# Constant matmuls on TensorE ahead of pieces for which the planned order expects it to wait

### Which function is being tuned?

```python
x = x + 0.5 * ffn(layernorm(x))
x = x + attention(layernorm(x))
x = x + 0.5 * ffn(layernorm(x))

def attention(x):          # 16 heads of 16 dims, 8 heads look back, 8 look ahead (ALiBi bias)
    scores = einsum("bhqd,bhkd->bhqk", q, k) / sqrt(16) + bias
    return einsum("bhqk,bhkd->bhqd", softmax(scores), v).reshape(B, S, D) @ Wf + bf

def ffn(x):                # 2 shared experts (hidden 128) and 16 routed ones (hidden 64), top 2
    out = sum(silu(x @ wg_s[n]) * (x @ wu_s[n]) @ wd_s[n] for n in range(2))
    weights, indices = top_k(softmax(x @ router_w), 2)      # weights then normalised
    for e in range(16):
        out += comb[:, e] * (silu(x @ wg_r[e]) * (x @ wu_r[e])) @ wd_r[e]
    return out
```

### What does the change do?

While the scheduler places a piece that takes a bank or a pair of banks on TensorE, it now compares the moment with two others: when TensorE finished its last piece, and when the earlier users of the bank had been read out. Where both lie at least 0.45 us (of assumed time) back, it notes a number of constant matmuls for that piece: the gap divided by 0.43 us, cut to an integer, at most 10. When the program is built, take and take_two emit that many matmuls (a 128x128 bf16 identity against 128x512 bf16 constants) into the piece's bank right after the bank wait. Nothing reads what they write; the piece's own first matmul starts the bank anew. So that they run before the data are there, every piece now waits for its bank first and for its data behind that. The order of the pieces, their banks and the other engines' lists stay as they were. The swaps left out below are of the same kind (logits, route, rank, gate and up, the three steps of an expert tile, qk, v, shift out, values, project).

```diff
--- before.py
+++ after.py
@@ -66,6 +66,9 @@
     return group_size(l, g) * S * 2 // RT + E - 1
 
 
+WARM_FROM, WARM_EACH, WARM_MOST = 0.45, 0.43, 10
+
+
 class Book:
 
     def __init__(self):
@@ -159,6 +162,7 @@
         self.size = {}
         self.order = {n: [] for n in NAMES}
         self.before, self.bank, self.index = {}, {}, {}
+        self.warm = {}
         self.known = set()
 
     def part(self, at, engine, cost, piece, needs=(), takes=(), lag=0.2):
@@ -246,6 +250,14 @@
                 (_, _, key, cost, lag, _, _), kind, got = best
                 heads[n][kind] += 1
                 self.order[n].append(key[0])
+                if n == "PE" and any(home[0] in ("bank", "banks") for home, _, _, _ in got):
+                    held = [("bank", home[1] + i) for home, _, _, _ in got for i in range(2 if home[0] == "banks" else 1)
+                            if home[0] in ("bank", "banks")]
+                    freed = [done[old][0] for home in held if home in tenant for old in tenant[home][1]]
+                    idle = now - max([free[n], *freed])
+                    if idle >= WARM_FROM:
+                        self.warm[next(who for home, _, who, _ in got if home[0] in ("bank", "banks"))] = min(
+                            WARM_MOST, int(idle / WARM_EACH))
                 for home, what, who, freed in got:
                     if home[0] == "banks":
                         self.bank[who] = home[1]
@@ -1005,6 +1017,12 @@
         def _(pe):
             tenant = {}
 
+            def warm(i, key):
+
+                for _ in range(plan.warm.get(key, 0)):
+                    pe.matmul(bank[i][:, :], ident_bf, cbf[:, 5 * P:7 * P].unsqueeze(1).broadcast_to((P, 2, 2 * P)),
+                              start=True, stop=True, skip_group_check=True)
+
             def take(key, freed, *freed_key):
 
                 i = plan.bank[key]
@@ -1012,6 +1030,7 @@
                     old, old_key = tenant[i]
                     pe.wait_ge(*old.at(*old_key))
                 tenant[i] = freed, freed_key
+                warm(i, key)
                 return bank[i]
 
             def take_two(key, freed, *freed_key):
@@ -1045,8 +1065,8 @@
                 if name == "transpose":
                     kind, l, b, d = of
                     src = xn[norm_buffer(kind, l, b)]
+                    ps = take(("xt", *of), act_lo, *of)
                     pe.wait_ge(*normal.at(kind, l, b, NT - 1))
-                    ps = take(("xt", *of), act_lo, *of)
                     for t in range(NT):
                         ins = pe.transpose(ps[:, P * t:P * t + P], src[:, t, P * d:P * d + P], ident32)
                     ins.then_inc(*xt_full.step(*of))
...
@@ -1117,8 +1137,8 @@
                 elif name == "tile transpose":
                     l, g, j = of
                     i = x_home(l, g, j)
+                    ps = take(("tx", *of), tx_out, *of)
                     pe.wait_ge(*tx_in[i].at(*of))
-                    ps = take(("tx", *of), tx_out, *of)
                     for d in range(ND):
                         for t in range(2):
                             ins = pe.transpose(ps[:, RT * d + P * t:RT * d + P * t + P],
...
@@ -1209,17 +1228,17 @@
                     ins.then_inc(*row_full.step(*of))
                 elif name == "shift out":
                     b, p = of
+                    ps = take(("shift", b, p), shift_out, b, p)
                     pe.wait_ge(*shift_step.at(b, p, 1))
-                    ps = take(("shift", b, p), shift_out, b, p)
                     pe.transpose(ps[0:2 * GH * NT, 0:P // 2].bitcast(BF16),
                                  shift[p % 2][:, :, :, :].rearrange("p a c n -> p (a c n)"), ident_bf
                                  ).then_inc(*shift_full.step(b, p))
                 elif name == "scores":
                     b, g, v = of
+                    both_u = 2 * v, 2 * v + 1
+                    two = take_two(("score", *of), exp_done, *of)
                     if v == 0:
                         pe.wait_ge(*shift_row[g % 2].at(b, g, 1))
-                    both_u = 2 * v, 2 * v + 1
-                    two = take_two(("score", *of), exp_done, *of)
                     for n in range(len(unit_tiles(g, 2 * v))):
                         for ps, u in zip(two, both_u):
                             hh, r = unit_tiles(g, u)[n]
@@ -1232,13 +1251,12 @@
                     ins.then_inc(*score_full.step(*of))
                 elif name == "values":
                     b, g, c = of
-
-                    pe.wait_ge(*masked.at(*of, c % 2))
                     if c == 0:
+                        take(("o", b, g), o_copied, b, g)
                         if g == 0:
                             for half in range(2):
                                 pe.wait_ge(*v_out.at(b, half))
-                        take(("o", b, g), o_copied, b, g)
+                    pe.wait_ge(*masked.at(*of, c % 2))
                     ps = psum("o", b, g)
...
```

More of the change, by code:

```diff
@@ L1056, in do @@
                         pe.wait_ge(*w_lo.at("route"))
+                    ps = take(("logits", l, b), logits_out, l, b)
                     act_ready("ffn", l, b)
-                    ps = take(("logits", l, b), logits_out, l, b)
                     xt = act_t[act_buffer("ffn", l, b)]
@@ L1066, in do @@
                     l, b = of
+                    ps = take(("route", l, b), route_step, l, b, "sum")
                     pe.wait_ge(*logits_out.at(l, b))
-                    ps = take(("route", l, b), route_step, l, b, "sum")
                     for t in range(NT):
@@ L1073, in do @@
                     l, b = of
+                    ps = take(("rank", l, b), place_step, l, b, "base")
                     pe.wait_ge(*route_step.at(l, b, "both"))
-                    ps = take(("rank", l, b), place_step, l, b, "base")
                     n = NT * E
@@ L1089, in do @@
                     l, b, j = of
+                    if name == "gate":
+                        w, full, freed = w_gate, gate_full, "g"
+                    else:
+                        w, full, freed = w_up, up_full, "u"
+                    ps = take(piece, h_step, *of, freed)
                     if (l, b, j) == (0, 0, 0):
@@ L1094, in do @@
                     xt = act_t[act_buffer("ffn", l, b)]
[L1095 to L1099, removed]
                     for d in range(ND):
@@ L1105, in do @@
                     l, b, half = of
+                    ps = take(("y", *of), x_new, "ffn", *of)
                     if half == 0:
@@ L1109, in do @@
                             pe.wait_ge(*h_lo.at(l, b, j))
-                    ps = take(("y", *of), x_new, "ffn", *of)
                     for i in range(2):
@@ L1128, in do @@
                     l, g, j = of
+                    ps = take(("tgu", *of), th_step, *of, "u")
                     pe.wait_ge(*tw_in[w_home(l, g, j)].at(*of))
                     pe.wait_ge(*tx_out.at(*of))
-                    ps = take(("tgu", *of), th_step, *of, "u")
                     weights, xt = t_w[w_home(l, g, j)], t_xt[index["t_xt", l, g, j]]
@@ L1142, in do @@
                     l, g, j = of
-                    pe.wait_ge(*th_step.at(*of, "u"))
                     weights, hidden = t_w[w_home(l, g, j)], t_h[index["t_h", l, g, j]]
                     halves = take_two(("ty", *of), ty_out, *of)
+                    pe.wait_ge(*th_step.at(*of, "u"))
                     for t in range(2):
@@ L1153, in do @@
                     b, m, w = of
+                    ps = take(piece, qk_step, *of)
                     if b == 0:
@@ L1157, in do @@
                     xt = act_t[act_buffer("att", 0, b)]
-                    ps = take(piece, qk_step, *of)
                     for d in range(ND):
@@ L1164, in do @@
                     b, half = of
+                    ps = take(piece, v_out, b, half)
                     if b == 0:
@@ L1167, in do @@
                     act_ready("att", 0, b)
-                    ps = take(piece, v_out, b, half)
                     token_product(ps, half, act_t[act_buffer("att", 0, b)], 2).then_inc(*v_full.step(*of))
@@ L1180, in do @@
                     b, g, v = of
+                    both_u = 2 * v, 2 * v + 1
+                    two = take_two(("row", *of), max_done, *of)
                     if g % 2 == 0 and v == 0:
@@ L1183, in do @@
                             pe.wait_ge(*scattered[w, g // 2].at(b, 2, 1))
-                    both_u = 2 * v, 2 * v + 1
-                    two = take_two(("row", *of), max_done, *of)
                     for n in range(len(unit_tiles(g, 2 * v))):
@@ L1254, in do @@
                     b, half = of
+                    ps = take(("proj", *of), x_new, "att", *of)
                     if half == 0:
@@ L1257, in do @@
                             pe.wait_ge(*o_ready.at(b, m))
-                    ps = take(("proj", *of), x_new, "att", *of)
                     for i in range(2):
```

### What did one profiled run look like?

How to read it: one execution, slowest core, us unless ns; L and a number is a source line. 1 busy time by engine, 2 the same in 40 slices (tenths; PEclk the granted TensorE clock), 3 DMA queues, 4 the chain that set the end, 5 groups by cost and what they waited for, 6 DMA issues and landing times.

```text
span 2076.5 us, 38761 instructions
## 1 busy us (share of the span) xinstructions
PE 1656.5 (80%) x13132; PEld 1142.2 (55%) x13132; DVE 1341.1 (65%) x3273; ACT 950.4 (46%) x1682; POOL 872.5 (42%) x935
## 2 busy tenths in 40 slices
PE   2768994888898998988887889898887777898481
PEld 2656773555665665654654556565555445565351
DVE  4783555878865656668778667665768865653432
ACT  2334552364554645544444455555554335464240
POOL 1671346563413232435434343333436646131724
PEclk8898997798999999977878999998998788899785
DMA  7367873655877768565468586666746885866994
GB/s 215 122 201 242 282 246 104 141 146 165 232 205 211 222 200 202 152 109 119 102 102 220 152 244 167 192 174 158 181 89 157 241 240 145 243 214 187 338 381 140
DMA packets 303675, 393.81 MB, mean 190 GB/s; under 512 B 38476, under 2 KB 220108, under 8 KB 303452
## 3 DMA queue, kind: packets, MB, share of 16 engines
q1 hardware_dynamic: 236376, 268.08, 48.2%
q0 software_dynamic: 24576, 67.14, 11.0%
q10 hardware_dynamic: 42528, 56.11, 8.6%
HBM read 188.84 MB, written 155.39 MB: 166 GB/s over the span
## 4 chain that ended last, share of the span: by engine, by line
PE 41%; DVE 17%; DMA 16%; issue 9%; SPq 7%; ACT 4%; POOL 4%; ACTq 1%; POOLq 0%; DVEq 0%
PE banks L1137 6%; PE banks L1027 5%; PE banks L1249 5%; PE banks L1028 4%; PE banks L1149 4%; PE banks L1029 4%; PE banks L1229 3%; PE banks L1124 3%; SPq L963 3%; PE banks L1262 3%; PE banks L1192 3%; DMA q_stack<-shift_t 3%; DMA t_w<-expert_w 2%; DVE row_max L1629 2%; DMA t_x<-sorted_x 2%
## 5 line engine op out<-in xcount | busy, mean ns | idle before, releaser
L1385 ACT ACTIVATE p_buf<-banks 128x1024 f32<-128x1024 f32 x320 | 321.5, 1024 | 244.1 <-PE banks L1229 185.8
L1629 DVE TENSOR_REDUCE row_max<-banks 128x2 f32<-128x1024 f32 (+2 forms) x384 | 316.1, 860 | 108.5 <-PE banks L1208 107.2
L1834 POOL TENSOR_SCALAR_AFFINE_SELECT p_buf<-p_buf 128x512 f32<-128x512 f32 x256 | 160.5, 642 | 456.6 <-ACT p_buf L1385 455.6
L1782 POOL DMA_INDIRECT sorted_x<-xn,position x224 | 220.8, 986 | 119.0 <-DVE position L1556 64.8
L1805 POOL DMA_INDIRECT y_tok<-sorted_y,position x192 | 185.0, 963 | 133.6 <-issue 51.4
L1249 PE MATMUL banks<-p_buf,v_rows 128*32 128x512 f32 (+3 forms) x2048 | 200.1, 494 | 21.9 <-POOL p_buf L1834 14.3
L1229 PE MATMUL banks<-q_stack,k_stack 52*128 52x512 f32 (+3 forms) x1024 | 167.6, 399 | 58.0 <-DMA q_stack<-shift_t 29.9
L1192 PE MATMUL banks<-k_stack,q_stack 50*128 50x512 f32 (+3 forms) x1024 | 170.9, 401 | 38.5 <-issue 12.8
L1137 PE MATMUL banks<-t_xt,t_w 128*64 128x128 f32 x2192 | 162.4, 294 | 28.6 <-DMA t_w<-expert_w 24.4
L1354 ACT ACTIVATE t_y<-banks 128x512 f32<-128x512 f32 x203 | 121.0, 597 | 121.7 <-PE banks L1149 104.6
L1340 ACT ACTIVATE t_xt<-banks 128x512 f32<-128x512 f32 x203 | 120.5, 599 | 106.9 <-PE banks L1124 86.8
(11 more groups left out here) (190 smaller groups left out, 3694.2 us busy)
## 6 DMA issues: line engine op xcount, KB each, us to landing
t_w<-expert_w SPq DMA_DIRECT2D x137, 256.0 KB
t_x<-sorted_x SPq DMA_DIRECT2D x137, 256.0 KB
sorted_y<-t_y SPq DMA_DIRECT2D x137, 256.0 KB
q_stack<-qk_part SPq DMA_DIRECT2D x192, 128.0 KB
k_stack<-qk_part SPq DMA_DIRECT2D x192, 128.0 KB
sorted_x<-zeros SPq DMA_DIRECT2D x69, 256.0 KB, 3.1
p_buf<-expert_w SPq DMA_DIRECT2D x66, 256.0 KB, 5.0
p_buf<-sorted_x SPq DMA_DIRECT2D x66, 256.0 KB, 4.7
```

The lines of the kernel that those rows point to most:

```text
L1385: act.activation(p_buf[c][:, 2 * v - u0:2 * v - u0 + 2, :], psum_two("score", *of)[:, :, :], ACT.Exp).then_inc(*exp_done.step(*of))
L1629: ins = dve.tensor_reduce(largest[:, :, row_tile(g, hh, r), hh // 2], src[:, :, col:col + q1 - q0], X, ALU.max)
L1782: pool.indirect_dma_start(sorted_x[l, group_of(l, b)], bass.IndirectOffsetOnAxis(ap=position[:, b, k, t:t + 1], axis=0), xn[buffer][:, t, ...
L1834: pool.affine_select(blocks, blocks, [[0, GH], [1 if ahead else -1, P]], ALU.is_ge, zero, base=0, channel_multiplier=-1 if ahead else 1).t ...
```

### How long did it take before?

| what | value |
|---|---|
| time, median of 3 runs (lowest to highest) | 2077.43 us (2064.16 to 2081.83) |
| time of the profiled execution | 2078.23 us |
| span of the profiled execution | 2076.5 us |
| mean granted TensorE clock in it, as a share of full | 0.876 |
| VectorE, ScalarE, GpSimd busy | 65%, 46%, 42% of the span |
| TensorE clock in 40 slices of the span, in tenths | 8898997798999999977878999998998788899785 |

### What did the forecast say?

TensorE was taken to bound more of the kernel than any other engine, but not all: busy 80% of the span, 41% of the chain. 2077 - 53 (clock recovered) + 15 (misplaced matmuls) gave about 2040 us, between 1975 and 2095.

### Did it help?

About level: a run takes 0.48% less time than it did.

| | before | after |
|---|---|---|
| time, median of 20 runs each (lowest to highest) | 2076.48 us (2062.20 to 2083.00) | 2063.97 us (2056.33 to 2073.12) |
| ratio to before, 95% interval | | 0.9952 (0.9933 to 0.9971) |
| profiled execution: time, span | 2078.23, 2076.5 us | 2057.21, 2055.5 us |
| mean granted TensorE clock in it | 0.876 | 0.905 |
| time at half clock in it, 2 x (1 - clock) x span | 515 us | 391 us |

In the clock records of all eight traces the granted clock stands at full or at half of it and at no third level (before, 57 stretches of each, 514 us of the span at half; after, 48 of each, 392 us), so that 2 x (1 - clock) x span is the time at half clock, to the rounding of the mean.

What follows compares the result with a forecast made beforehand.

Steps and rivals of the forecast that it cites:

- two terms of the sum: TensorE's recovered clock: full clock throughout would take off some 105 us, and constant matmuls recover about half, 53 us.
- the expected clock: On TensorE, half clock for 515 us; constant matmuls in waits for data were to recover about half of its cost.
- the forecast's own price: TensorE's half clock: 105 us of time for 515 us at half clock, 0.2 us per us.
- The second term: Worth of TensorE's clock at the end: 211 us of the chain at half clock, some 105 us saved at full clock.
- the share: TensorE's part of the chain that ended last, 41%, taken to be the same in the time at half clock.
- The cost of the misplaced ones: Some 400 constant matmuls on TensorE, a sixth on no real wait and on the chain: 67 x 0.23 = 15 us.
- a rival: Gaps miss TensorE's real waits: 300 matmuls on the chain, 20 us recovered, 2126 us; slower by over 1% had chance 0.18.

### Why was the forecast wrong, step by step?

The forecast was 2040 us, 37 us faster; measured were 2063.97 us against 2076.48, a ratio of 0.9952 (0.9933 to 0.9971). A change within 1% had been given a chance of 0.21. The direction and the mechanism were right: matmuls of constants put in front of waiting pieces do hold TensorE's clock up (0.876 to 0.905 in the profiled executions, 0.881 to 0.900 by the medians of all runs), and they alone, without the swapped waits, gave the same 0.9952 (0.9920 to 0.9984). The size was wrong by a factor of three to four, in two terms of the sum that multiply: how much clock comes back, and what it is worth at the end.

**The main cause of the small gain: a third of the expected clock came back, 81 us and not 258.** The forecast assumed that half of the 515 us at half clock would go, and that the places were of the right kind. By the medians of all runs half clock went from 493 to 412 us, though on different chips; with the constant matmuls alone, measured on one chip, it went from 492 to 416. (The two profiled executions have 515 and 391, which is 124 us and still under half of 258.) At the forecast's own price of 0.2 us for each us at half clock, 81 us are worth 17 us and not 53. The places come from an assumed schedule, which ends at 1931 us and has 283 us of TensorE idle time, against 420 us in the span of the profile. It asked for 187 constant matmuls and not 400, at 69 of 2018 pieces. They met 32 of the 182 real waits of 0.45 us or more, with 122 of their 349 us, and for two stretches of 364 us or more there were none at all. The long waits were cut at ten matmuls, 2.3 us of 17 in one case, and the clock was at half again behind it. That the longest waits are too long for ten of them was said in the forecast and came true.

**The second term: each microsecond of half clock is worth 0.12 us at the end, not 0.2.** The forecast took TensorE's 41% of the chain that ended last as the part of its time that counts, and half of that as what full clock saves, and so 105 us of time for 515 us at half clock. That full clock would save half of that time is shown by no run; the trace before has 0.43 us against 0.23 for a 128x512 product, a saving of 0.47, by which the 105 us would by estimate be 98. Measured at the end were 10 us (6 to 14) for the 81 us of the change, 0.12 us per us (0.07 to 0.17). With the constant matmuls only in waits that every trace had, where they hold up almost nothing, 128 us of half clock less gave 15 us (9 to 21), again 0.12 (0.07 to 0.17). A third reading is an estimate: TensorE was busy for 345 of the 514 us at half clock in the profiled execution before, so at a saving of 0.47 full clock would take 0.31 us off its work in each of these us, and 0.12 of 0.31 is about two fifths. That is near what added work showed: of the 95 us by which 400 constant matmuls, added where TensorE did not wait, made it busier, 0.36 reached the end in the profiled execution (34 us) and 0.26 by the medians (25 us).

It was not the share that failed: in the stretches at half clock TensorE has 247 of 514 us of the chain before, 0.48 and not less than 0.41. What failed was that time taken from one chain would come off the end. The traces suggest why, but no run isolates it: other chains are nearly as long. TensorE's part of the chain fell from 851 us to 781 with the change and to 718 with the better placed matmuls, but the span fell by only 21 and 26 us; VectorE and DMA rose from 33% of the chain to 38% and 39%. The shares of one chain differ from trace to trace, too: with the swapped waits alone these two have 36%.

**The cost of the misplaced ones, 15 us in the forecast, does not show as a loss.** There were more of them than supposed, 98 of 187 with no wait behind them, 39 us of TensorE's time. At 0.26 to 0.36 of it that is, by estimate, 10 to 14 us, near the forecast's figure. But without these 98 the kernel took 0.9956 (0.9927 to 0.9985) of the time before, the same as with them: they too held the clock up, as half clock was 457 us without them and 412 with them. The forecast had named a rival: that the assumed gaps don't sit where TensorE really waits, and the kernel gets slower, 2126 us. It was right about the places, as 150 of the 182 waits stayed uncovered and half of the matmuls had no wait behind them; the loss that it drew from this did not come.

**More of the same doesn't help.** With the same rule on the real waits of the trace, 539 matmuls at 174 pieces, half clock fell to 308 us and the time stayed at 0.9943 (0.9912 to 0.9974). Part of that is the price above; part is that many of TensorE's waits are for the PSUM bank that the matmuls would be written to. At 77 of the 174 places the wait lay ahead of the constant matmuls, 118 us of it (23 of them the first piece's wait for data), and they then ran behind the wait and in the way of the piece. How the two parts divide there was not measured.

**What stays open** is the part of the swapped waits. Alone they gave 0.9978 (0.9959 to 0.9997), the constant matmuls alone 0.9952, both together 0.9952: by their middle values the two don't add up, and the intervals allow the swap anything from nothing to 0.4%.

### What carries over to other kernels?

Before a stage's clock is repaired, measure what that engine's time is worth: add a known amount of its work where it doesn't wait and see how much reaches the end; here it was 25 to 34 of 95 us, and the share of the chain, 41%, promised more. Read the clock from all runs of a kernel: here the two profiled executions differ by 124 us at half clock, and the medians by 81. Matmuls that only keep TensorE busy belong at waits that are seen in the trace, and in a bank that is free for the whole of the wait; those written here into the bank that the next piece waited for ran behind the wait, as the three behind 4.66 us did. A static plan's gaps can differ from the real ones enough that most of what hangs on them misses: here 32 of 182 waits were met.

### What did the runs show of the hardware?

TensorE's clock fell not only right behind long waits. The timeline of the kernel before shows two waits of a third and two thirds of a microsecond, and behind them a 128x512 product (L1027) of 0.69 us, where one at 910.84 us takes 0.39:

```profile
905.14 0.50 PE L1192 MATMUL banks<-k_stack,q_stack 50*128 50x384 f32 x4 [0.34 <-DVE row_max L1629]
905.48 0.28 PE L1208 MATMUL banks<-cbf 64*128 64x256 bf16 x2
906.42 0.50 PE L1229 MATMUL banks<-q_stack,k_stack 52*128 52x512 f32 x2 [0.66 <-DVE act_t L1642]
906.85 0.69 PE L1027 MATMUL banks<-act_t,w_attn 128*128 128x512 f32 x1
```

By the clock records the granted clock there was full from 903.6 to 907.0 us, a stretch whose longest wait is the 0.66 us shown, and half from 907.0 to 910.4. Constant matmuls that filled no wait went with more clock, too: the 98 that had no wait behind them with 457 - 412 = 45 us less at half clock, by the medians of all runs. The 400 that were added where TensorE did not wait went with 66 us less.
